# Last pass of a graph network: relu taken in VectorE's addition, scale and shift shared by three engines

**Profiler page.** The page is one execution under the profiler, slowest core; times in us unless marked ns, Lnnn a source line. Parts: engine busy times, 40 slices in busy tenths (PEclk is TensorE's granted clock), DMA queues, the critical chain, the costliest instruction groups (busy, mean ns, idle before and its releaser), DMA issues.

```text
span 895.2 us, 12481 instructions
## 1 busy us (share of the span) xinstructions
PE 756.1 (84%) x3922; PEld 358.0 (40%) x3922; DVE 754.8 (84%) x1635; ACT 780.3 (87%) x790; POOL 674.9 (75%) x761
## 2 busy tenths in 40 slices
PE   1444468899999999999999999999999999996472
PEld 1111123344444444444444444444444444444462
DVE  1999988899999999999999999999999952326995
ACT  5999998999999999999999999999999921117995
POOL 6699999999998888888888888888888420000675
PEclk9766669999999999999999999999999999997976
DMA  7799887987888879878877797879776300699999
GB/s 228 205 271 258 187 236 173 225 195 197 210 239 200 190 197 241 192 190 197 237 194 189 194 235 189 189 188 236 190 187 153 94 1 1 229 383 337 330 378 375
DMA packets 262693, 191.18 MB, mean 214 GB/s; under 512 B 210018, under 2 KB 210274, under 8 KB 261090
## 3 DMA queue, kind: packets, MB, share of 16 engines
q1 hardware_dynamic: 262482, 190.38, 77.9%
q10 hardware_dynamic: 144, 0.00, 0.0%
HBM read 91.52 MB, written 48.50 MB: 156 GB/s over the span
## 4 chain that ended last, share of the span: by engine, by line
ACT 40%; DVE 31%; POOL 13%; PE 10%; issue 4%; DMA 1%; DVEq 0%; ACTq 0%; SPq 0%; POOLq 0%
DVE ps_t L888 21%; ACT wgt L588 13%; ACT ps_t L597 6%; ACT ps_t L599 6%; ACT ps_t L593 5%; ACT adj_in L582 5%; PE ps_z L1049 5%; DVE x_in L872 4%; DVE wgt L850 4%; POOL adj_cut L462 3%; PE ps_o L1065 2%; PE ps_t L1065 2%; POOL adj_in L457 2%; POOL x_turn L473 2%; POOL x1p L499 1%
## 5 line engine op out<-in xcount | busy, mean ns | idle before, releaser
L1049 PE MATMUL ps_z<-adjT,x1p 128*128 128x512 f16 x1536 | 343.7, 381 | 0.0
L1034 PE MATMUL ps_h<-w0T,x_turn 128*128 128x512 f16 x768 | 197.2, 412 | 79.3 <-DVE x_in L872 68.1
L888 DVE TENSOR_TENSOR ps_t<-ps_t,wgt 128x1024 f32<-128x1024 f32 x192 | 234.9, 1223 | 27.8 <-ACT ps_t L593 26.9
L850 DVE SCALAR_TENSOR_TENSOR wgt<-wgt,ps_t 128x1024 f32<-128x1024 f32 x192 | 224.7, 1214 | 16.1 <-ACT ps_t L599 16.0
L1049 PEld LDWEIGHTS ps_z<-adjT,x1p 128*128 128x128 f16 x1536 | 149.7, 98 | 180.5 <-issue 2.4
L582 ACT ACTIVATE wgt<-adj_in,neg_mu 128x1024 f32<-128x1024 f32 x192 | 205.6, 1134 | 8.3 <-POOL adj_in L457 8.2
L588 ACT ACTIVATE wgt<-wgt 128x3072 f32<-128x3072 f32 x64 | 176.5, 2758 | 0.0
L1065 PE MATMUL ps_o<-zT,w_sel 128*128 128x512 f16 x684 | 157.0, 379 | 0.8 <-DMA w_sel<-w_planes 0.8
L1034 PEld LDWEIGHTS ps_h<-w0T,x_turn 128*128 128x128 f16 x768 | 75.8, 104 | 192.7 <-issue 113.8
L462 POOL TENSOR_TENSOR adj_cut<-adj_in,adj_cut 128x1024 f16<-128x1024 f32 x64 | 136.6, 2134 | 5.4
L1065 PEld LDWEIGHTS ps_o<-zT,w_sel 128*128 128x128 f16 x684 | 66.7, 98 | 82.1 <-DMA w_sel<-w_planes 1.8
(11 more groups left out here) (218 smaller groups left out, 857.6 us busy)
## 6 DMA issues: line engine op xcount, KB each, us to landing
adj_in<-in_adj_dram SPq DMA_DIRECT2D x64, 512.0 KB, 4.0
x_in<-in_x_dram SPq DMA_DIRECT2D x64, 256.0 KB, 4.3
x_spill<-x_in SPq DMA_DIRECT2D x28, 512.0 KB, 3.3
out_spill<-o_stage SPq DMA_DIRECT2D x49, 256.0 KB, 3.0
w_sel<-w_planes SPq DMA_DIRECT2D x8, 1024.0 KB, 5.2
adjT<-x_spill SPq DMA_DIRECT2D x6, 1024.0 KB, 12.3
out_dram<-adjT SPq DMA_DIRECT2D x5, 1024.0 KB, 6.1
adjT<-out_spill SPq DMA_DIRECT2D x4, 1024.0 KB, 12.6
```

Of the source, the lines that this page charges most:

```text
L850: v.scalar_tensor_tensor(out=wgt[:, m % 2, j, :], in0=wgt[:, m % 2, j, :], scalar=SUM_SCALE / W0_SCALE, in1=tot, op0=ALU.mult, op1=ALU.mul ...
L888: v.tensor_tensor(tot, tot, wgt[:, n % 2, j, :], ALU.add).then_inc(dve_tot, 1)
L1034: last = te.matmul(ps_h[:, n % 2, :], xT[:, n % 2, left, c, :], w0T[:, right, c, :], start=(c + i == 0), stop=(c == C - 1 and i == 2))
L1049: last = te.matmul(ps_z[:, u % 2, :], x1p[:, b % 2, left, t, k * P:(k + 1) * P], adjT[:, b % 2, right, t, half * HALF:(half + 1) * HALF], ...
```

**Starting point.**

- time, median of 3 runs: 899.39 us
- the profiled execution: 897.02 us, span 895.2 us
- busy over the span: PE 84%, DVE 84%, ACT 87%, POOL 75%
- last TensorE product of the main pass ends: about 809.5 us
- first ScalarE pass on batch n = 0: 813.71 us

**Task.**

```python
x = _layernorm(x + _L0_gnn_ref(x, adj, ...))              # four gaussian kernels over adj, then a projection
# second layer, _L1_gnn_ref(x, adj, ...):
W = expert_w[top1]                                        # one of 4 experts for each batch, by its mean row
support = jnp.einsum('bnh,bhk->bnk', x, W)
out = jnp.einsum('bnm,bmk->bnk', adj, support)
# mean and var of out for each expert and feature, over all rows of that expert's batches
y = (out - m) * inv * bn_gamma[top1][:, None, :] + bn_beta[top1][:, None, :]
x = _layernorm(x + jax.nn.relu(y))
```

**Modification.**

- `relu(n, ...)` of ScalarE becomes `affine(n, ...)`: scale and bias without the maximum. The maximum with zero is taken by VectorE in the instruction that adds x1: even rows now use `scalar_tensor_tensor` (max, add) where they used `tensor_tensor`, odd rows use max in the place of a multiplication by one.
- The scale and bias of n = 2 and n = 5 is done by Pool, with `tensor_scalar` over four chunks of 1024 columns; that of n = 5 stands before Pool's rows of n = 2. Of n = 0, VectorE does columns 0 to 255, ScalarE 256 to 511 and Pool 512 to 1023; before, ScalarE did them in twelve pieces.
- ScalarE's order: its pass for batch n + 1 now stands where that of n stood, one batch ahead.
- o of n = 6 and 7 is fetched in four DMAs of 512 columns by two chunks, the first two once TensorE has transposed four rows of the old batch, in the place of two DMAs behind all eight rows.

```diff
--- before.py
+++ after.py
...
@@ -244,6 +244,20 @@
 
         def is_even(j):
             return j % 2 == 0 or j >= END_ROWS
+
+
+
+        BY_POOL = (2, 5)
+        DVE_COLS, ACT_COLS, POOL_COLS = slice(0, 2 * P), slice(2 * P, HALF), slice(HALF, NR)
+
+        def affine_done(n):
+            if n in BY_POOL:
+                return pool_affine, C * (BY_POOL.index(n) + 2)
+            return act_affine, C * (n + 1 - sum(m < n for m in BY_POOL))
+
+        def landed_o(n):
+
+            return o_back[n % RING], 32 if n < RING else 64 + (32 if n % RING else 0)
 
         def std_group(n, half):
 
@@ -383,16 +397,17 @@
                         sp.wait_ge(pe_z, TILES)
                     elif n == 5:
                         sp.wait_ge(pe_o, TILES)
-                    else:
-
-                        sp.wait_ge(pe_back, (n - RING + 1) * T)
-                        wait(sp, *landed(o_back, n - RING))
-
                     for k in range(2):
                         sp.wait_ge(o_stored[k], (b + 1) * T * 8)
+                    src = out_spill.rearrange("b (h c p) n -> b h p c n", h=2, p=P)[b]
+                    if n >= RING:
+                        for at in range(0, NR, HALF):
+                            sp.wait_ge(pe_back, (n - RING) * T + at // P + G)
+                            for h in range(2):
+                                sp.dma_start(o_buf[i][h][:, :, at:at + HALF], src[h][:, :, at:at + HALF]).then_inc(o_back[i], 16)
+                        return
                     for h in range(2):
-                        src = out_spill.rearrange("b (h c p) n -> b h p c n", h=2, p=P)[b, h]
-                        sp.dma_start(o_buf[i][h], src).then_inc(o_back[i], 16)
+                        sp.dma_start(o_buf[i][h], src[h]).then_inc(o_back[i], 16)
 
             def store_y(n):
                 for g in range(2):
@@ -551,7 +566,23 @@
                     g.tensor_scalar(row, row, r_neg[:, n % 4, t:t + 1], r_std[:, n % 4, t:t + 1],
                                     ALU.add, ALU.mult).then_inc(pool_out, 1)
 
+            def affine(n, columns):
+
+                i, b = n % RING, batch_of(n)
+                for k in range(C):
+                    g.tensor_scalar(o_chunk(i, k)[:, columns], o_chunk(i, k)[:, columns], b_sb[:, b, k:k + 1],
+                                    b_sb[:, b, C + k:C + k + 1], ALU.mult, ALU.add).then_inc(pool_affine, 1)
+
+            pool.wait_ge(act_o, TILES)
+            pool.wait_ge(dve_affine, C)
+            affine(0, POOL_COLS)
+            pool.wait_ge(dve_bn, BN_ALL)
+            pool.wait_ge(*landed_o(BY_POOL[0]))
+            affine(BY_POOL[0], slice(0, NR))
             for n in range(NB):
+                if n == 2:
+                    pool.wait_ge(*landed_o(BY_POOL[1]))
+                    affine(BY_POOL[1], slice(0, NR))
                 if n in (0, NB - 1):
                     minus_mean(n, 0, G)
                     pool.wait_ge(act_std, std_group(n, 0))
@@ -660,22 +691,19 @@
             s.activation(e_sb[:, :, 0:C], e_lnv[:], ACT.Exp, scale=-0.5).then_inc(act_bn, 1)
             act.wait_ge(dve_bn, BN_DONE)
 
-            def relu(n, chunks):
+            def affine(n, chunks):
 
                 i, b = n % RING, batch_of(n)
                 if n == 1:
                     act.wait_ge(dve_bn, BN_ALL)
-                if chunks[0] == 0:
-                    wait(act, act_o, TILES if n < 2 else 0)
-                    wait(act, *landed(o_back, n))
-                pieces = [slice(0, NR)]
-                if n == 0:
-                    chunks = range(C) if chunks[0] == 0 else ()
-                    pieces = [slice(0, P), slice(P, HALF), slice(HALF, NR)]
-                for piece in pieces:
-                    for k in chunks:
-                        s.activation(o_chunk(i, k)[:, piece], o_chunk(i, k)[:, piece], ACT.Relu,
-                                     bias=b_sb[:, b, C + k:C + k + 1], scale=b_sb[:, b, k:k + 1]).then_inc(act_relu, 1)
+                if n < 2:
+                    act.wait_ge(act_o, TILES)
+                if n > 0:
+                    act.wait_ge(*landed_o(n))
+                columns = ACT_COLS if n == 0 else slice(0, NR)
+                for k in chunks:
+                    s.activation(o_chunk(i, k)[:, columns], o_chunk(i, k)[:, columns], ACT.Identity,
+                                 bias=b_sb[:, b, C + k:C + k + 1], scale=b_sb[:, b, k:k + 1]).then_inc(act_affine, 1)
 
             def odd_squares(n, h):
 
@@ -708,21 +736,23 @@
                 act.wait_ge(act_lnv, lns[0])
                 s.activation(r_std[:, at, first:last], r_lnv[:, at, first:last], ACT.Exp, scale=-0.5).then_inc(act_std, 1)
 
-            for n in range(NB + 1):
-                if n < NB:
-                    relu(n, (0, 1))
-                if 0 <= n - 2:
-                    odd_squares(n - 2, 1)
-                    inverse_std(n - 2, G if n == 2 else 0, T)
-                if n < NB:
-                    relu(n, (2, 3))
+            affine(0, range(C))
+            affine(1, range(C))
+            odd_squares(0, 0)
+            inverse_std(0, 0, G)
+            for n in range(2, NB + 1):
+                ahead = n + 1 < NB and n + 1 not in BY_POOL
+                if ahead:
+                    affine(n + 1, (0, 1))
+                odd_squares(n - 2, 1)
+                inverse_std(n - 2, G if n == 2 else 0, T)
+                if ahead:
+                    affine(n + 1, (2, 3))
                 if n == NB:
                     act.wait_ge(pool_nmr, 1)
                     norm(NB - 2, range(G, T))
-                if 0 <= n - 1:
-                    odd_squares(n - 1, 0)
-                if n in (1, NB):
-                    inverse_std(n - 1, 0, G)
+                odd_squares(n - 1, 0)
+            inverse_std(NB - 1, 0, G)
             inverse_std(NB - 1, G, T)
             act.wait_ge(dve_nmr, 1)
             norm(NB - 1, range(G + G // 2, T))
@@ -957,6 +987,10 @@
 
             batch_shares(NB - 1, NB)
             assert done[0] == BN_DONE
+            dve.wait_ge(act_o, TILES - G)
+            for k in range(C):
+                v.tensor_scalar(o_chunk(0, k)[:, DVE_COLS], o_chunk(0, k)[:, DVE_COLS], b_sb[:, NB - 1, k:k + 1],
+                                b_sb[:, NB - 1, C + k:C + k + 1], ALU.mult, ALU.add).then_inc(dve_affine, 1)
             batch_shares(0, NB - 1)
             assert done[0] == BN_ALL
 
@@ -986,9 +1020,10 @@
                         wait(dve, pool_out, (n - 3) * T)
                     dve.wait_ge(pe_back, j + 1)
                     if is_even(j):
-                        v.tensor_tensor(row, ps_y[t % 4], row, ALU.add).then_inc(dve_y2, 1)
+                        v.scalar_tensor_tensor(out=row, in0=ps_y[t % 4], scalar=0.0, in1=row, op0=ALU.max,
+                                               op1=ALU.add).then_inc(dve_y2, 1)
                     else:
-                        v.scalar_tensor_tensor(out=row, in0=ps_y[t % 4], scalar=1.0, in1=row, op0=ALU.mult, op1=ALU.add,
+                        v.scalar_tensor_tensor(out=row, in0=ps_y[t % 4], scalar=0.0, in1=row, op0=ALU.max, op1=ALU.add,
                                                accum_out=r_mv[:, n % 4, t, 0:1]).then_inc(dve_y2, 1)
                 if 0 <= j - 1 < NB * T and is_even(j - 1):
                     tail_stats(j - 1)
@@ -1097,12 +1132,14 @@
 
                 for t in range(T):
 
-                    if t == 0:
-                        pe.wait_ge(act_relu, C if n == 0 else C * n + 3 * C)
-                    if n == 0 and t == 1:
-                        pe.wait_ge(act_relu, 2 * C)
+                    if n == 0 and t == 0:
+                        pe.wait_ge(dve_affine, C)
+                    if n == 0 and t == 2:
+                        pe.wait_ge(act_affine, C)
                     if n == 0 and t == G:
-                        pe.wait_ge(act_relu, 3 * C)
+                        pe.wait_ge(pool_affine, C)
+                    if n > 0 and t == 0:
+                        pe.wait_ge(*affine_done(n))
                     wait(pe, dve_y2, n * T + t - 3)
                     for c in range(C):
                         last = te.transpose(ps_y[t % 4][:, c * P:(c + 1) * P], o_chunk(n % RING, c)[:, t * P:(t + 1) * P],
```

More of the change, by code:

```diff
@@ L145, in gnn_program @@
         act_w0 = sem("act_w0")
-        act_bn, act_relu, act_ssq, act_out = (sem(f"act_{k}") for k in ("bn", "relu", "ssq", "out"))
-        pool_small, pool_out = (sem(f"pool_{k}") for k in ("small", "out"))
+        act_bn, act_affine, act_ssq, act_out = (sem(f"act_{k}") for k in ("bn", "affine", "ssq", "out"))
+        pool_small, pool_out, pool_affine = (sem(f"pool_{k}") for k in ("small", "out", "affine"))
         act_lnv, act_std = sem("act_lnv"), sem("act_std")
-        dve_nmr, dve_out = sem("dve_nmr"), sem("dve_out")
+        dve_nmr, dve_out, dve_affine = sem("dve_nmr"), sem("dve_out"), sem("dve_affine")
         dve_tot, dve_ws, dve_rest, dve_y, dve_stat, dve_mv = (
```

**Forecast.** ScalarE, never free, bounds the last pass; relieved, VectorE would end 5.5 us earlier, but the DMA engines can give back only 4.9 us; the smaller decides, 899.4 to 894.5 us, range 891.5 to 898.5 us.

**After the run.** The edit hardly moved the run time (-0.49%).

The changed kernel takes 895.33 us, median of seven runs (893.98 to 896.87), against 899.39 us before (seven runs, 897.49 to 901.04): ratio 0.9951, 95% interval 0.9938 to 0.9963, so 4.1 us less between the medians, and 3.3 to 5.6 us by the interval.

A forecast was written before the change was run, and what follows sets the result against it.

The forecast's parts named there:

- VectorE becomes the bound of the engines: Last pass: VectorE's 60.2 us of rows plus 1.3 and about 1.5 us end near 879.7 us, 5.5 us earlier.
- The maximum inside the addition: VectorE's additions in the last pass: with `maximum` inside, its row costs the same.
- ScalarE made VectorE wait at each batch: Last pass: VectorE's 68.5 us against 60.2 us in full flow; the rest is waiting for ScalarE, at stage start and each batch.
- The DMA engines have 4.9 us of idle time to give: From 820 to 840 us, 75% and 76% busy: about 4.9 us of lost transfer time, minus what stays idle.
- the smaller term decides: Between VectorE's 5.5 us and the DMA engines' 4.9 us, the smaller sets the gain: about 4.9 us, 899.4 to 894.5 us.
- Pool ends ahead of VectorE: Last pass: Pool takes 3.1 us for half of batch 0, about 6 us each for batches 2 and 5, yet finishes before VectorE.
- ScalarE's relief: Last pass: ScalarE loses batches 2 and 5, 9.8 us, and most of the 8 us spent on batch 0.
- Batch 0's share: ScalarE at batch 0 of the last pass: 8 us spent, of which three quarters of the batch's work removes most.
- The other side: Pool, with 15 us more ahead of its rows, normalises late; stores bunch, end at 902 us; chance of slower 0.07.

**Why the forecast held, and where its steps were off.**

The table has, from one trace of each kernel, the times behind the start of the stage (ScalarE's first instruction on batch n = 0 in the last pass), in us. The main pass ahead of it varies by 3.2 us between executions and is left out this way. A root is the 1/std of a group of rows, which ScalarE computes and Pool needs before it can normalise them. A ratio is the timed one, to the kernel before measured alongside.

| kernel | timed, ratio to before | VectorE's last aggregate | last store issued | end of span |
|---|---|---|---|---|
| before | 1 | 71.7 | 75.0 | 81.5 |
| changed | 0.9951 | 65.0 | 69.5 | 78.2 |
| changed, ScalarE does batches 2 and 5 | 0.9996 | 65.0 | 74.3 | 81.4 |
| changed, ScalarE does batch 0 alone | 1.0010 | 66.9 | 74.2 | 81.6 |
| changed, batches 2 and 5 done by nobody | 0.9954 | 65.0 | 67.6 | 77.8 |
| changed, o fetched whole | 0.9954 | 65.0 | 69.4 | 77.9 |
| changed, one batch not stored | 0.9917 | 65.0 | 68.9 | 75.3 |
| before, one batch not stored | 0.9981 | 71.7 | 75.0 | 81.5 |

**The main cause.** The gain comes from taking work off ScalarE in two places at once: most of batch 0, and batches 2 and 5. Before, ScalarE was busy without a gap from the start of the stage for 64 us. Through its roots it paced Pool's rows (Pool waited 1.78 us for them at four groups of rows and 3.50 us at another), and through its passes, behind which TensorE transposes, it paced VectorE's (five waits of 0.5 to 1.7 us behind the first addition, 5.6 us in all). One of each, from the kernel before:

```profile
835.23 0.69 DVE L989 TENSOR_TENSOR x1p<-ps_t,x1p 128x512 f32<-128x512 f32 x1 [1.69 <-PE ps_t L1108]
...
848.09 6.01 POOL L551 TENSOR_SCALAR x1p<-x1p,adj_in 128x512 f32<-128x512 f32 x8 [1.78 <-ACT adj_in L709]
```

With both places relieved the last store is issued 5.5 us earlier (69.5 instead of 75.0 us). Put either back and the gain is gone: with ScalarE doing batches 2 and 5 the kernel took 899.45 us, with ScalarE doing batch 0 alone 900.78 us, each beside 899.76 us for the kernel before. In the first, ScalarE's roots come late; in the second, Pool, which has the two batches, starts its unbroken 37 us of work 4.5 us later than in the changed kernel. The last store comes 74.3 and 74.2 us behind the start of the stage, by two different roads. ScalarE's new order, one batch ahead, and the maximum in VectorE's addition stood in all these kernels; what they are worth by themselves no run shows.

**Where the rest of the 5.5 us went.** Into the backlog of the DMA engines, the transfers still under way or waiting when the last store is issued. The span ended 6.5 us behind the issue of the last store before and 8.6 us after, so 2.1 us are given back and 3.4 us stay, beside a timed 4.1 us (3.3 to 5.6). With one batch's store left out of the changed kernel, VectorE's end did not move, the last store was issued 0.7 us earlier and the span's end came 2.9 us earlier, 6.4 us behind that issue; with the same store left out of the kernel before, nothing in the stage moved. The timed ratios point the same way but do not prove it alone: 0.9917 beside 0.9951 is 3.1 us (1.1 to 5.1) for the changed kernel, and 0.9981 is 0.6 to 2.8 us for the kernel before. One more reading says the same: with nobody doing the two batches the last store was issued 1.9 us earlier and the end came only 0.4 us earlier.

Over the whole stage the mean DMA share is 0.95 before and 1.00 in the changed kernel, 0.95 and 0.96 with either part put back, and 1.00 and 0.99 with batches 2 and 5 done by nobody and with o fetched whole. A stretch in full use reads about 1.05, and the slow end described below is counted in. So the changed kernel has next to no idle DMA time left in this stage, and a further relief of the engines finds nothing to fill. Where the idle time was is seen in SyncE's queue, which holds the fetch of o for n = 7 behind the store of batch 0's second half, and that store waits for Pool's rows. The fetch, before, changed, and changed with ScalarE doing batches 2 and 5:

```profile
835.46 0.39 SPq L395 DMA_DIRECT2D wgt<-out_spill  x1
```

```profile
834.19 0.44 SPq L407 DMA_DIRECT2D wgt<-out_spill  x1
```

```profile
838.50 0.44 SPq L407 DMA_DIRECT2D wgt<-out_spill  x1
```

Behind the start of the stage that is 21.8, 17.2 and 21.8 us; with ScalarE doing batch 0 alone it is 21.7 us, with batches 2 and 5 done by nobody 17.2 us. No run moves this fetch alone.

The DMA engines at the end, before (880 to 896 us) and changed (878 to 896 us), GB/s in 40 slices:

```profile
GB/s 410 405 405 410 410 389 338 338 410 369 369 399 374 404 405 374 399 404 399 374 404 307 399 384 384 379 384 379 400 379 394 389 384 394 389 154 0 0 0 0
```

```profile
GB/s 410 423 391 401 396 410 419 401 414 401 410 419 401 414 405 405 419 396 414 410 401 423 401 405 423 401 414 401 410 414 396 328 187 68 55 36 5 0 0 0
```

Before, the rate dips to 338 and 307 GB/s and ends sharply; after, it stands at 391 to 423 GB/s, as from a queue that never runs dry, until 75 us behind the start of the stage (80 us before), and then falls over some 2 us, about as long as the 2.1 us given back. A slow end is there in every trace whose rate held until the end, also with either part put back, and missing in the three whose rate dipped there: the kernel before and both kernels without one store. Why the rate falls slowly there no run shows. The Trainium skill, "HBM Reference", Specifications (TRN2), says that a core streaming alone reaches about 425 GB/s, bounded by its 16 DMA engines, and that with both cores of a pair streaming each gets about 358 GB/s. The trace comes near the first, 4% below it (a mean of 408 GB/s from 877 to 887 us at a DMA share of 1.05); the second no run here shows.

Point by point:

- *VectorE becomes the bound of the engines, with its end 5.5 us earlier.* Right in direction. It has no wait from its first addition on and needs 62.3 us to its last aggregate where 63 us were forecast; that end comes 6.7 us earlier, 65.0 us behind the start of the stage instead of 71.7 us. But the last store also waited for Pool: it came 1.9 us earlier when nobody did batches 2 and 5, with VectorE's end unmoved. The maximum inside the addition costs nothing: two rows take 1.89 us, 1.88 us before. That ScalarE made VectorE wait at each batch was too much: waits of 0.5 us or more stand in batch 0 and in front of four of the other seven.
- *The DMA engines have 4.9 us of idle time to give, and the smaller term decides.* Right as a mechanism, and the term that was mis-sized: 4.1 us were timed and 3.3 us read in the stage. The forecast subtracted nothing for what stays idle, where the second stretch of 10 us still has a share of 0.91, and it had no term for the last 2 us at a low rate. The full rate did end about 5 us earlier (75 instead of 80 us behind the start of the stage); the slow end took 2 us of it back.
- *Pool ends ahead of VectorE.* Wrong in the end, and right for the rows ahead of the last batch. Pool's pass of 1024 columns takes 1.20 us, not the 1.5 us that the 512-column row suggested in proportion, so a batch takes 4.8 us and not 6. Yet Pool is busy with no gap worth the name for 37 us, stands in the chain that ended last, and ends its last four rows at 884.63 us, where VectorE ends its last two at 884.00 us. What was missed is that Pool's rows cannot start before ScalarE's roots (it waits 0.54 and 2.77 us for them ahead of its unbroken work), so its idle time ahead of them is only partly usable. It cost the changed kernel little (0.4 us in the run with nobody doing the batches), and it is where the traces put the loss when batch 0 stays with ScalarE.
- *ScalarE's relief was counted as one sum of time.* The two pieces do not add. With one of them alone the kernel is as slow as before and the last store comes 0.7 or 0.8 us earlier; with both it comes 5.5 us earlier, since each alone leaves another road of nearly the old length. Batch 0's share was also over-counted: its twelve pieces took 6.8 us of ScalarE's time and not 8 us.
- *Fetching o of the last two batches in quarters.* Not in the sum, rightly: with whole fetches the ratio is 0.9954 beside 0.9951.
- *The other side, in which Pool normalises late, the stores bunch behind a full queue and the kernel takes 902 us.* The bunching came, at 2.1 us, and not the loss.

**What to carry to other kernels.**

When one engine feeds two others, as ScalarE here by its passes and its roots, ask what each part of a relief leaves as the next longest road: two parts that are each worth nothing without the other can be worth the whole gain together, so that undoing one at a time overstates each. Read the gain at the issue of the last store and again at the end of the span; the difference between the two is the transfer backlog, and a run with one store left out prices it. A chain drawn through an engine does not prove that the engine costs anything: take its work away and look at the end.

**What the hardware showed beyond that.**

**A clock drop in the main pass made the two profiles look equal.** Timelines of TensorE, before and changed (in brackets the idle time in front):

```profile
773.03 2.76 PE L1065 MATMUL ps_o<-zT,w_sel 128*128 128x512 f16 x12 [0.81 <-DMA w_sel<-w_planes]
...
774.59 4.45 PE L1100 MATMUL ps_o<-zT,w_sel 128*128 128x512 f16 x12 [2.30 <-DMA w_sel<-w_planes]
```

Windows of the changed kernel there (stretch, length, busy of PE, PEld, DVE, ACT, POOL, clock as a share of 2.4 GHz, DMA share, GB/s):

```profile
772.00:776.00 4.00, 1.70 (x7) 0.60 (x6) 0.69 (x1) 0.60 (x1) 0.00 (x0) 0.89 0.91 272
776.00:780.00 4.00, 4.00 (x15) 1.51 (x13) 0.29 (x1) 0.60 (x1) 0.00 (x0) 0.68 1.06 405
```

The same fetch of expert weights held TensorE up for 0.81 us in one execution and 2.30 us in the other. In the second the granted clock then fell, to a mean of 0.68 from 776 to 780 us (part of the stretch at 1.2 GHz, part at 2.4), and the twelve products took 4.45 us where they had taken 2.76 us. Together these are the 3.2 us by which the stage began later. The change does not touch the main pass, and a trace of the kernel before, with one store left out behind it, has the stage beginning late as well, at 816.43 us.

**VectorE and Pool both take longer when they work on rows in SBUF at the same time.** In the changed kernel VectorE's last two passes of 512 columns take 1.37 us while Pool works on four others, and these take 3.45 us. With batches 2 and 5 done by nobody Pool is through 0.07 us into VectorE's two, and they take 0.99 us and Pool's four 3.02 us. ScalarE works on its own two rows beside VectorE's in both. Lines of the changed kernel, then of that run:

```profile
881.18 3.45 POOL L566 TENSOR_SCALAR adjT<-adjT,adj_in 128x512 f32<-128x512 f32 x4 [1.99 <-ACT adj_in L737]
...
882.63 1.37 DVE L1038 TENSOR_SCALAR adjT<-adjT,adj_in 128x512 f32<-128x512 f32 x2
```

```profile
876.71 3.02 POOL L566 TENSOR_SCALAR adjT<-adjT,adj_in 128x512 f32<-128x512 f32 x4 [1.99 <-ACT adj_in L731]
...
879.66 0.99 DVE L1032 TENSOR_SCALAR adjT<-adjT,adj_in 128x512 f32<-128x512 f32 x2
```

The Trainium skill, "GPSIMD Engine Reference", section 1 (Specifications), says that GpSimd's SBUF interfaces are shared with VectorE and contend with VectorE instructions in a 2-port mode or with two SBUF inputs. The two pairs of durations agree with a shared interface; in which mode VectorE ran no run here shows.
